# Tile order at the end of the first batch, placing of the feed-forward's first rows, and low-rank blocks made by GpSimd

**Trace summary.** One profiled execution on the slowest core, in us unless ns is written; L12 is line 12 of the kernel. 1 busy time (PEld: TensorE's weight loads), 2 busy tenths in 40 slices (PEclk: granted clock), 3 DMA queues, 4 the chain that ended last, 5 costly groups with the idle time before them and its releaser, 6 DMA issues.

```text
span 3865.5 us, 57677 instructions
## 1 busy us (share of the span) xinstructions
PE 3772.6 (98%) x21960; PEld 2075.2 (54%) x21960; DVE 3183.9 (82%) x3084; ACT 2824.4 (73%) x3681; POOL 9.0 (0%) x16
## 2 busy tenths in 40 slices
PE   7899999999999999999999999999899999999999
PEld 6344444444444444444444444333388888888887
DVE  5899999999999999999999999999855555555554
ACT  3789889888888988988988888989633333333333
POOL 0000000000000000000000000000000000000000
PEclk9999999999999999999999999999999999999999
DMA  6444443444443443443344334443100101001010
GB/s 192 109 94 95 93 101 93 93 102 93 101 96 92 96 102 93 95 105 91 92 99 96 88 89 102 95 96 84 35 31 23 44 22 42 25 28 39 22 44 22
DMA packets 213108, 304.70 MB, mean 79 GB/s; under 512 B 90352, under 2 KB 110832, under 8 KB 212272
## 3 DMA queue, kind: packets, MB, share of 16 engines
q1 hardware_dynamic: 212656, 300.31, 32.1%
q10 hardware_dynamic: 128, 0.03, 0.0%
HBM read 180.72 MB, written 117.44 MB: 77 GB/s over the span
## 4 chain that ended last, share of the span: by engine, by line
PE 79%; ACT 11%; DVE 6%; issue 4%; DMA 1%; ACTq 0%; DVEq 0%; SPq 0%
PE ps L624 17%; PE ps L599 13%; PE ps L726 12%; PE ps L706 12%; PE ps L537 8%; ACT pr L990 6%; PE ps L682 5%; DVE acc L1330 4%; PE ps L648 3%; PE ps L540 3%; PE ps L711 1%; ACT rl L996 1%; ACT xin L943 1%; ACT rl L1000 1%; PE ps L509 1%
## 5 line engine op out<-in xcount | busy, mean ns | idle before, releaser
L990 ACT ACTIVATE pr<-ps 128x1024 f32<-128x1024 f32 x2048 | 1982.7, 1030 | 244.3 <-PE ps L599 238.4
L1330 DVE TENSOR_TENSOR acc<-acc,pr 128x2048 f32<-128x2048 f32 x752 | 1719.9, 2287 | 49.2 <-ACT pr L990 16.9
L624 PE MATMUL ps<-pr,vst 128*32 128x512 f32 x8192 | 1017.7, 600 | 0.0
L599 PE MATMUL ps<-qst,kst 50*128 50x512 f32 x4096 | 806.6, 461 | 51.2 <-ACT pr L990 41.7
L599 PEld LDWEIGHTS ps<-qst,kst 50*128 50x128 f32 x4096 | 342.9, 184 | 730.7 <-ACT pr L990 530.6
L1141 ACT ACTIVATE rb<-ps,scf 128x512 f32<-128x512 f32 x256 | 176.3, 689 | 389.3 <-PE ps L711 389.3
L624 PEld LDWEIGHTS ps<-pr,vst 128*32 128x32 f32 x8192 | 209.7, 109 | 431.4 <-issue 416.9
L726 PE MATMUL ps<-tP,hh_ 128*128 128x512 f32 x1024 | 405.0, 395 | 2.6 <-DVE hl_ L1570 2.6
L706 PE MATMUL ps<-yh,tT 128*128 128x512 f32 x1024 | 404.8, 395 | 0.0
L706 PE MATMUL ps<-yl,tT 128*128 128x512 f32 x1024 | 399.9, 391 | 0.0
L726 PE MATMUL ps<-tP,hl_ 128*128 128x512 f32 x1024 | 399.6, 390 | 0.0
(11 more groups left out here) (169 smaller groups left out, 3449.1 us busy)
## 6 DMA issues: line engine op xcount, KB each, us to landing
qst<-q_scratch SPq DMA_DIRECT2D x128, 256.0 KB, 4.7
kst<-k_scratch SPq DMA_DIRECT2D x128, 256.0 KB, 7.1
q_scratch<-stg SPq DMA_DIRECT2D x112, 256.0 KB
k_scratch<-stg SPq DMA_DIRECT2D x112, 256.0 KB
v_scratch<-vsg SPq DMA_DIRECT2D x64, 256.0 KB, 3.0
qst<-q_scratch SPq DMA_DIRECT2D x128, 128.0 KB, 5.0
kst<-k_scratch SPq DMA_DIRECT2D x128, 128.0 KB, 7.6
vst<-v_scratch SPq DMA_DIRECT2D x128, 128.0 KB, 4.7
```

The source lines that it names most:

```text
L599: ins = e.matmul(ps[:, 2 * c + hh, :], kst[rows, r, j, t * 128:(t + 1) * 128], qst[rows, r, j, c * 512:(c + 1) * 512], start=True, stop=True)
L624: ins = e.matmul(ps[32 * c4:32 * c4 + 32, 4 + j, :], vst[:, r, t, 32 * hh:32 * hh + 32], pr[:, sl, c, hh, :], start=(t == 0), stop=(t == 7 ...
L990: e.activation(pr[:, sl, c, :, :], ps[:, 2 * c:2 * c + 2, :], ACT.Exp, scale=SCALE).then_inc(s_exp, 1)
L1330: e.tensor_tensor(acc[:, j, :], old, new, ALU.add).then_inc(s_add, 1)
```

**Timings so far.**

| what | value |
|---|---|
| median of 3 runs | 3868.25 us (3866.79 to 3868.27) |
| the profiled execution | 3867.23 us, span 3865.5 us |
| TensorE, matmuls | 3772.6 us busy (98%) |
| VectorE | 3183.9 us busy (82%) |
| ScalarE | 2824.4 us busy (73%) |
| GpSimd | 9.0 us busy |
| granted clock of TensorE, 80 to 120 us and 120 to 160 us | 0.83 and 0.96 |
| granted clock of TensorE, 2780 to 2800 us and 2800 to 2820 us | 0.66 and 1.00 |
| TensorE busy in 2760 to 2780, 2780 to 2800 and 2800 to 2820 us | 16.46, 13.44 and 17.49 us |
| one tile of v, first to last matmul | starts at 90.24 and 92.74 us, 12 matmuls |

**Task.**

```python
x = x + attn(layernorm(x), w_qkv, wo, lambda_*, norm_w)
x = x + ffn(layernorm(x), fast_b, w_fc, w_proj, u, v, gate)

def attn(x, ...):                       # differential attention
    q, k, v = split(x @ w_qkv);  q1, q2 = split(q);  k1, k2 = split(k)
    a = softmax(q1 k1^T * scale) - lam * softmax(q2 k2^T * scale)
    out = a @ v                         # then RMS norm of each head, times norm_w * 0.2
    return transpose_mix(out) @ wo

def ffn(x, ...):                        # tern(w) = -1, 0 or 1, scale(w) = mean |w| of a row
    h = x @ (tern(w_fc) * scale).T + gate * (x @ v.T @ fast_b.T @ u.T)     # hidden 2048, rank 16
    r = max(h, 0)
    return (r * r) @ (tern(w_proj) * scale).T
```

**Modification.** In the first batch the second half's tiles come in the order that later batches have: all of q and k, then the last three of v. The flag and the row of `mh` are issued inside the tiles of v. The buffers of the feed-forward are laid out anew (`x2` where `acc` is, `yh` where `x2` was), so that the first rows are loaded behind the first sum of the last pair. Their statistics are taken by VectorE behind the last addition of probabilities, ahead of the other work of the turn to the feed-forward. GpSimd makes `fbm` and `dg` in place of VectorE. The transpose of `us` and the copy `ut` move into the last pair. The last products with v no longer have a turn of ternary weights between them. The turns of the first rows use banks 3 and 2 of PSUM and are mixed with the low-rank weights, and the row scales are made behind the first up-projection.

```diff
 def kind_of(T):
     C, i = divmod(T, 12)
-    return C, ORDER[C % 2 if C >= 2 else 0][i]
+    return C, ORDER[C % 2][i]
...
+FIRST_TURN = (6, 5)
+def rows_bank(n, k):
+    return 6 + k % 2 if n else 3 - k % 2
...
# buffers
-            x2 = sbuf(al, "x2", [128, 2, 4, E])
+            yh = sbuf(al, "yh", [128, 2, 4, 512], FR)
             xn = sbuf(al, "xn", [128, 4, E])
...
+            x2 = sbuf(al, "x2", [128, 2, 4, E])
             yl = sbuf(al, "yl", [128, 2, 4, 512], FR)
...
# GpSimd
+            e.wait_ge(s_fb, 16 * 12)
+            e.wait_ge(s_sc, n_half(16 * (NPAIR - 2) + 15, 1))
+            for t8 in range(8):
+                e.tensor_scalar(fbm[:, t8, :], fba[:], ind[:, t8:t8 + 1], None, ALU.mult).then_inc(s_fbm, 1)
+            e.wait_ge(s_pv, NSLOT)
             e.wait_ge(s_sum, 2 * NPAIR)
             e.memset(on1[:], 1.0).then_inc(s_pool, 1)
+            e.wait_ge(s_scl, n_scale(NP))
+            for n in range(4):
+                e.tensor_scalar(dg[:, n, :], ident[:], scp[:, 0, n:n + 1], None, ALU.mult).then_inc(s_dg, 1)
...
# SyncE: sync_rows, and where it is called
-                e.wait_ge(s_pv, NSLOT - 3 + n)
-                probabilities_read(e, s_add, s_sum, NSLOT - 4 + n)
+                e.wait_ge(s_sum, 2 * NPAIR - 1 + n)
...
-                if T in (10, 21):
+                if T in (10, 22):
                     sync_x(e, 2 if T == 10 else 3)
...
                     sync_posts(e, P, d)
+                    if d == 5 and P == NPAIR - 1:
+                        sync_rows(e, 0)
             sync_post(e, NPAIR - 3, 16)
-            sync_rows(e, 0)
...
# TensorE, first batch
+                if T == 21:
+                    pe_tile(e, T, T % 4, 0, 10)
+                    pe_flag(e, 0, 0)
+                    pe_tile(e, T, T % 4, 10, 12)
+                    pe_flag(e, 0, 1)
+                else:
+                    pe_tile(e, T, T % 4, 0, 12)
+                k = i - FIRST_TURN[C]
+                if 0 <= k < 4:
...
-            pe_flag(e, 0, 0)
-            pe_flag(e, 0, 1)
             flag = load_flag(e, 0)
...
# TensorE, last pair and behind it
+                    if P == NPAIR - 1 and d == 5:
+                        pe_low_rank_u(e)
...
             pe_pv(e, NSLOT - 3)
             pe_pv(e, NSLOT - 2)
-            pe_ternary(e, 7, 2)
             pe_pv(e, NSLOT - 1)
             pe_sum(e, NPAIR - 1, 1)
-            pe_low_rank_factors(e)
-            pe_ternary(e, 7, 3)
             pe_low_rank_weights(e, 0)
             pe_low_rank_weights(e, 1)
-            pe_row_scales(e)
+            pe_low_rank_v(e)
+            pe_ternary(e, 7, 2)
+            pe_ternary(e, 7, 3)
+            pe_turn_rows(e, 0, 0)
+            pe_turn_rows(e, 0, 1)
+            pe_low_rank_weights(e, 2)
+            pe_turn_rows(e, 0, 2)
+            pe_low_rank_weights(e, 3)
+            pe_turn_rows(e, 0, 3)
             pe_post(e, NPAIR - 1, 3)
-            for k in range(4):
-                pe_turn_rows(e, 0, k)
-            pe_low_rank_weights(e, 2)
-            pe_low_rank_weights(e, 3)
             pe_low_rank(e, 0)
...
+                    if n == 0 and i == 0:
+                        pe_row_scales(e)
...
# ScalarE, first batch
+                if T == 21:
+                    sync_shift(e, 0)
...
-            sync_shift(e, 0)
             for P in range(NPAIR):
...
# VectorE, first batch
+                if T == 20:
                     dve_flag(e, 0, 0)
...
+                if T == 21:
+                    dve_flag(e, 0, 1)
+                    dve_flag(e, 0, 2)
+                    flag = load_flag(e, 0)
+                    dve_shift(e, flag, 0)
...
# VectorE, last pair and behind it
+                        if P == NPAIR - 1 and (d, half) == (7, 1):
+                            for n in range(5):
+                                dve_ln_step(e, 3, n)
...
+                        if P == NPAIR - 1 and (d, half) == (6, 0):
+                            e.wait_ge(s_w2p, 1)
+                            e.wait_ge(s_sc, n_half(16 * (NPAIR - 2) + 15, 1))
+                            e.tensor_copy(ut[:].rearrange("p g n -> p (g n)"), ps[:, 6, 0:256]).then_inc(s_w2v, 1)
...
-            dve_turn_ternary(e, 7, 2)
             dve_post(e, NPAIR - 2, 9, 1)
-            for t8 in range(8):
-                e.tensor_scalar(fbm[:, t8, :], fba[:], ind[:, t8:t8 + 1], None, ALU.mult)
-            e.tensor_copy(ut[:].rearrange("p g n -> p (g n)"), ps[:, 1, 0:256]).then_inc(s_w2v, 1)
-            dve_turn_ternary(e, 7, 3)
-            for n in range(5):
-                dve_ln_step(e, 3, n)
-            for n in range(4):
-                ins = e.tensor_scalar(dg[:, n, :], ident[:], scp[:, 0, n:n + 1], None, ALU.mult)
-            dve_post(e, NPAIR - 1, 1, 0)
-            for n in range(6, 11):
+            dve_ln_step(e, 3, 6)
+            e.wait_ge(s_pv, NSLOT - 1)
+            for n in range(7, 11):
                 dve_ln_step(e, 3, n)
...
             dve_low_rank_weights(e, 0)
+            dve_turn_rows(e, 0, 0)
             dve_low_rank_weights(e, 1)
-            for k in range(4):
-                dve_turn_rows(e, 0, k)
-            e.tensor_copy(prow[:], ps[:, 1, :]).then_inc(s_prow, 1)
+            dve_turn_rows(e, 0, 1)
+            dve_turn_ternary(e, 7, 2)
+            dve_post(e, NPAIR - 1, 1, 0)
             dve_low_rank_weights(e, 2)
+            dve_turn_rows(e, 0, 2)
+            dve_turn_ternary(e, 7, 3)
+            dve_turn_rows(e, 0, 3)
             dve_low_rank_weights(e, 3)
...
+                    if n == 0 and i == 0:
+                        e.wait_ge(s_prp, 1)
+                        e.tensor_copy(prow[:], ps[:, 7, :]).then_inc(s_prow, 1)
```

More of the change, by code:

```diff
@@ L67, in ternary_bank @@
 def ternary_bank(i, m):
-    return 7 if m == 2 and i < NP - 1 else 6
+    return 7 if m == (2 if i < NP - 1 else 3) else 6
+def rows_bank(n, k):
+    return 6 + k % 2 if n else 3 - k % 2
 def sum_bank(P, j):
@@ L81, in kind_of, with shift_bank @@
     C, i = divmod(T, 12)
-    return C, ORDER[C % 2 if C >= 2 else 0][i]
+    return C, ORDER[C % 2][i]
+def shift_bank(P):
+    return 0 if P else 4
 def turned(P):
@@ L164, in build @@
                 fbm = sbuf(al2, "fbm", [128, 8, 128])
+                ut = sbuf(al2, "ut", [128, 2, 128])
             sb2 = sbuf(al, "sb2", [128, 2, 512])
@@ L235, in build @@
                              "s_rmex", "s_on", "s_oth", "s_otl", "s_owo", "s_x2v"))
-        s_scl, s_lru = sem("s_scl"), sem("s_lru")
+        s_scl, s_lru, s_fbm, s_dg = (sem(n) for n in ("s_scl", "s_lru", "s_fbm", "s_dg"))
         s_abs, s_tern, s_ttr, s_tt, s_w2p, s_w2a, s_w2v, s_vta, s_vtv, s_prow = (
             sem(n) for n in ("s_abs", "s_tern", "s_ttr", "s_tt", "s_w2p", "s_w2a", "s_w2v", "s_vta", "s_vtv", "s_prow"))
+        s_vp, s_prp = sem("s_vp"), sem("s_prp")
         s_yt, s_yh, s_yl, s_zp, s_za, s_zv, s_up, s_rb, s_sb, s_hh, s_hl, s_dn, s_dfin, s_fo, s_res = (
@@ L545, in pe_flag @@
         def pe_flag(e, b, n):
-            bk = 6 if b else 7
+            bk = 6 if b else 5
             if n == 0:
@@ L552, in pe_flag @@
                 else:
-                    e.wait_ge(s_xtl, 12)
+                    e.wait_ge(s_xtl, 10)
                 e.matmul(ps[0:8, bk, 0:4], ind[:], nmx[:, 24:28], start=True, stop=True).then_inc(s_flp, 1)
@@ L563, in pe_shift @@
         def pe_shift(e, flag, P):
-            r, base_pe, base_dve = P % RING, 33 * P, 34 * P
+            r, base_pe, base_dve, b0 = P % RING, 33 * P, 34 * P, shift_bank(P)
             with e.If(flag > 0):
@@ L570, in pe_shift @@
                 else:
-                    e.wait_ge(s_v, 8)
+                    e.wait_ge(s_xtl, 12)
+                    e.wait_ge(s_flv, 5)
                 for i in range(32):
@@ L577, in pe_shift @@
                     for c in range(2):
-                        t = e.matmul(ps[:, 2 * (i % 2) + c, :], qst[rows, r, sl % 2, st * 128:(st + 1) * 128],
+                        t = e.matmul(ps[:, b0 + 2 * (i % 2) + c, :], qst[rows, r, sl % 2, st * 128:(st + 1) * 128],
                                      kst[rows, r, sl % 2, c * 512:(c + 1) * 512], start=True, stop=True)
@@ L581, in pe_shift @@
                 e.wait_ge(s_gdve, base_dve + 32)
-                e.transpose(ps[:, 0, 0:128], mx[:], ident[:]).then_inc(s_gpe, 1)
+                e.transpose(ps[:, b0, 0:128], mx[:], ident[:]).then_inc(s_gpe, 1)
                 e.wait_ge(s_gdve, base_dve + 34)
@@ L676, in pe_post @@
                     if X >= NPAIR - 2:
-                        e.wait_ge(s_yl, 4)
+                        e.wait_ge(s_prow, 1)
                     if X:
@@ L733, in pe_turn_rows @@
         def pe_turn_rows(e, n, k):
-            bk = 6 + k % 2
+            bk = rows_bank(n, k)
             e.wait_ge(s_lnv, 16 * (3 + n + 1))
@@ L743, in pe_turn_rows @@
                     e.wait_ge(s_x2v, NPAIR)
+            elif k:
+                e.wait_ge(s_vtv, 2)
             else:
-                e.wait_ge(s_tt, 32)
```

(100 more changed lines are left out.)

25 lines of the change are left out of this document (7 added, 18 removed).

**Outcome.** About level: a run takes 0.27% less time than it did.

| | before | changed |
|---|---|---|
| median | 3867.56 us (3863.78 to 3870.13, 8 runs) | 3856.57 us (3853.85 to 3858.41, 8 runs) |
| ratio | | 0.9973, 95% interval 0.9964 to 0.9983 |
| profiled execution | 3867.23 us, span 3865.5 us | 3858.41 us, span 3856.7 us |

What follows compares the result with a forecast made beforehand. The prediction took TensorE to bound the kernel nearly everywhere, with gains only where it stands idle. It summed 4.5 us at the start of attention and 8.5 us at the turn to 13 us, so 3855 us, between 3850 and 3861 us.

Steps and rivals of the forecast that it cites:

- 4.5 us at the start of attention: Start of attention: TensorE's 9.45 us wait for the row of mh shrinks, and 4.5 us of that stays as gain.
- 8.5 us at the turn to the feed-forward: Turn to the feed-forward: first up-projection 9.5 us earlier, less about 1 us for the row scales, leaves 8.5 us.
- The prediction's reason: Turn: first rows already loaded in the last pair, so statistics start right behind the last addition, near 2770 not 2781.41 us.
- the wait shrinks to about 4 us: Start of attention: TensorE's wait for the row of mh falls from 9.45 us to about 4 us.
- this row would land 5 to 6 us sooner: Start of attention: the row of mh lands 5 to 6 us earlier, as q and k precede two tiles of v.
- a loss by VectorE's statistics of the next rows: Start of attention: these statistics already wait 6.54 us for xin, loaded no earlier, so the first additions trail.
- 9.5 us of earlier up-projection: Turn to the feed-forward: the first up-projection starts near 2789 us instead of 2798.65 us, 9.5 us less.
- The 1 us for the row scales: Turn to the feed-forward: row scales now lie among full TensorE work and cost about 1 us.
- The way to the other side: Rival: three effects eat both gains, ending at 3870 us; chances 0.05 for within 0.2%, 0.02 for slower by over 0.2%.
- slow clock behind the gaps: Part of the 3870 us rival: new waits keep TensorE's clock low behind both gaps; no chance of its own.
- early statistics that delay the ternary copies: Part of the 3870 us rival: the early statistics delay the ternary copies; no size or chance of its own.
- GpSimd's blocks: Part of the 3870 us rival: GpSimd's blocks disturb VectorE's additions in the last pair; no chance of its own.

Runs made afterwards that it cites:

- third buffer: Changed kernel with the last tile of v of the first batch staged in buffer sq instead of vsg: 3855.47 us, 0.9969 of the kernel before.

**Why the prediction was right, and where its terms missed.**

**Total.** Forecast were 3855 us and 13 us gained; measured are 3856.57 us and 11.0 us. Two terms were forecast, 4.5 us at the start of attention and 8.5 us at the turn to the feed-forward. In the two profiled executions, which lie 8.8 us apart, they are 1.9 us (as it reaches the last pair) and 7.0 us, and the second is 10.0 us gained behind VectorE's last addition less 3.0 us lost ahead of it, in the last pair. The term of the start differs between executions: three further traces with the same start reach the last pair 3.0 to 4.8 us sooner than the trace before, so 4.5 us is not excluded as its size, though the path to it was another than forecast.

**Main cause.** The gain is the early load of the feed-forward's first rows, together with a TensorE order that keeps up with it. With the load and the statistics put back behind the last pair, and the rest of the change kept, the kernel took 3865.46 us, 0.9997 of the kernel before (0.9988 to 1.0007). With only a turn of ternary weights (their transposes by TensorE) put back between the last two products with v, it took 3860.62 us. The traces give the same picture without the start, from the first column sum of the last pair to the first up-projection of the feed-forward:

| kernel | us | less the changed kernel |
|---|---|---|
| before | 47.98 | +7.0 |
| changed | 41.00 | |
| changed, rows loaded and measured late | 50.66 | +9.7 |
| changed, one turn of ternary weights put back | 44.80 | +3.8 |
| changed, copy of ut ahead of the ternary weights | 39.05 | -2.0 |

The two losses, 8.9 and 4.05 us by the times, sum to more than the 11.0 us of the whole change, so they can't be added: each part is worth its full price only beside the other. The prediction's reason holds: the statistics begin right behind the last addition (2771.03 us) and no longer wait for the load. Its places look better than they are. It put the statistics near 2770 us and the first up-projection near 2789 us, in the times of the kernel before; they came at 2771.03 and 2789.79 us, but by its own sum the gain of the start should have moved both 4.5 us further ahead. What it had nearly exact is the stretch between the two: 19 us forecast, 18.8 us measured, against 28.7 us from the end of the last addition before.

**The start: the step that failed was "the wait shrinks to about 4 us".** TensorE still waited 5.85 us. The first score needs the row of mh, written by DMA. That this row would land 5 to 6 us sooner was right: it was issued 5.0 us sooner, and with a third buffer, which removed the newly found wait, the first score began at 98.12 us instead of 103.31 us, released by that row. But with the last three tiles of v in a row, ScalarE's copy of the third needs the buffer of the first, whose store is still under way: it waited 4.99 us, ended at 101.0 us, and the first score began at 101.16 us (100.20 to 101.79 us in the four traces with two slots). The prediction looked at what the flag on the magnitudes of q and k needs, not at how often a buffer with two slots comes round in the new order. It had allowed for a loss by VectorE's statistics of the next rows; they stayed where they were (104.57 us against 104.90 us), while the first addition came 2.15 us sooner. With the third buffer it came 3.3 us sooner still, so the statistics are not the wait that cost here.

**The last pair: a cost that the prediction did not have.** It does not mention that the copy of ut (the transposed low-rank factor, which VectorE copies out of PSUM) moves. Moved into the last pair, this copy stood behind the ternary weights on VectorE while holding the bank that the next turn of ternary weights needs. TensorE waited 2.66 us for it and then ran at half pace for about 7 us: ScalarE's exponentials waited 3.93 and 2.78 us for scores, and the last one began 5.8 us later against the first sum of the pair. VectorE's last addition ended 3.0 us later by the same mark. With the copy moved ahead of the ternary weights the first distance was 16.2 us instead of 21.8 us, but the feed-forward began only 2 us earlier by the same mark, and the time (3855.09 us) can't be told from that of the changed kernel. More than half of the delay was hidden, since VectorE had additions of its own to catch up on: with the copy moved ahead its last addition ends 3.4 us behind the start of the last exponential, against 0.6 us in the changed kernel.

**The turn.** 8.5 us net were forecast, out of 9.5 us of earlier up-projection; in the traces 7.0 us are left once the 1.9 us carried from the start are taken off, because of the 3.0 us of the last pair. Behind the last addition the limit is VectorE's row of work: from the first statistics to the first low-rank matmul it is 16.1 us in the changed kernel and 16.0 us with the early copy of ut; only where TensorE's own order was made late, by the turn put back between the last products, did it grow, to 21.3 us. The 1 us for the row scales did not show: from the first up-projection to the first of the delayed output projections it is 9.03 us, against 8.97 us before. TensorE did spend 1.02 us on them at 2793.14 us, in a stretch in which it waited for VectorE before. What it is worth that GpSimd makes the masks and the scaled identities was not tried alone; VectorE took 1.66 and 0.84 us for them before, so an estimate from these two is about 2.5 us.

**The way to the other side.** A slow clock behind the gaps, early statistics that delay the ternary copies, and GpSimd's blocks were named as what could eat the gains. The clock did cost, inside the last pair; behind the gap at the start it was low in both kernels (0.50 and 0.51 from 101 to 109 us), so it decided nothing there. The delayed ternary copies cost nothing that shows as long as no turn of ternary weights stood between the last products: with one put back there, TensorE waited 3.45 us for such a copy. GpSimd's cost was small: while its blocks ran, one addition took 2.43 us instead of 2.29 us, and the loss in the last pair vanished with them still in place.

**What to carry to other kernels.**

When work of the same kind is bunched by a reorder, count how often its staging buffer comes round, and compare with the time of its store. When a small transpose and its copy are moved into a busy loop, the price is not the copy but the bank it holds: ask which queue the copy stands in, and behind what. Before pricing a wait of TensorE, ask whether another engine is behind anyway; 5.5 us returned to TensorE were worth 2 us here. And before reading a term of a few us from two traces, look how far traces of the same code lie apart: here it was 2.9 us at one place.

**What the runs showed of the hardware.**

The granted clock fell to 0.5 of full speed behind waits of TensorE of only 0.89 and 0.50 us, and not in every execution. Pair 0 is the same work in all six kernels traced. In the changed kernel the two waits end at 141.09 and 142.10 us. These are its stretches (length, busy us and instructions of PE, PEld, DVE, ACT and POOL, granted clock, DMA share, GB/s):

```profile
140.00:142.00 2.00, 0.71 (x4) 0.18 (x2) 1.92 (x1) 1.98 (x3) 0.00 (x0) 1.00 0.00 0
142.00:144.00 2.00, 1.90 (x14) 0.74 (x18) 1.98 (x1) 1.79 (x2) 0.00 (x0) 0.74 0.66 160
144.00:146.00 2.00, 2.00 (x14) 0.33 (x8) 1.90 (x2) 0.00 (x0) 0.00 (x0) 0.50 1.06 174
```

And these of the kernel with the early copy of ut, where the same two waits (0.89 and 0.51 us) end at 139.6 and 140.6 us:

```profile
138.00:140.00 2.00, 1.11 (x10) 0.48 (x6) 2.00 (x2) 1.45 (x3) 0.00 (x0) 1.00 0.00 0
140.00:142.00 2.00, 1.49 (x16) 0.55 (x18) 1.90 (x2) 2.00 (x3) 0.00 (x0) 1.00 0.34 57
142.00:144.00 2.00, 2.00 (x18) 0.75 (x11) 1.90 (x2) 0.87 (x2) 0.00 (x0) 1.00 1.15 211
```

Full speed is 2.4 GHz and 0.50 of it 1.2 GHz. From the additions of steps 11 and 12 of pair 0 to the column sum of its second half it is 15.4 us in the kernel before, the changed one and the one with the third buffer, all of which had the dip, and 13.8 us in the other three, which had none. A loss of 1.6 us thus comes and goes between executions, and it hid 1.6 us of what the third buffer had won against the three traces without it. The Trainium skill, in "TensorE: Matmul & The Clock Gate", Part 1, says that the number of slow matmuls at the start of a kernel differs from run to run of the same kernel. The traces show such a difference in the middle of one, with 1.6 us between one execution and another.

GpSimd took 13.3 us for the eight mask blocks of 128x128 that VectorE made in 1.66 us, and 2.90 us for the four scaled identities that VectorE made in 0.84 us. Both were off the path: the masks were begun at 2722.71 us and first read at 2774.88 us, the identities were done by 2778.18 us and read at 2793.14 us.
